# Eight-core four-layer residual block: the front stage's kernel stores, base linear and convolution banks in another order

### Which function is being tuned?

```python
# cut to what matters
def L0(u, ..., length):                      # S4D: a long convolution
    K = 2 * Re(einsum('hn,hnl->hl', Ct, exp(dtA * arange(512))))   # a kernel for each of 32 channels
    y = irfft(rfft(u, 1024) * rfft(K, 1024))[..., :512] + u * D[:, None]
    return y * (arange(512) < length)        # causal convolution over 512, masked
def L1(x, ids, ...):                         # linear 512 -> 512 with a rank-16 adapter for each batch row
    return x @ base_weight.T + base_bias + (x @ A[ids].T) @ B[ids].T
def L2(x, ..., block_table, seqlens):        # q, k, v projections, rmsnorm, rope, paged attention
    ...                                      # 32 query heads, 8 key heads, 512 cached keys + 32 new, then Wo
def L3(x, weights, condition):               # 32 -> 32 channel mix chosen by condition
    return einsum('bct,bcd->bdt', x, weights[condition])
x = x + L0(x); x = x + L1(x); x = x + L2(x); x = x + L3(x)
```

### Which lines change?

The diff changes the front stage alone, in these places:

- the second half's kernel stores are all issued by ScalarE, between its later work; SyncE issues none of them;
- the second 1 MB projection weight is loaded by SyncE behind the Toeplitz loads, no longer by ScalarE at the start;
- VectorE leaves the first half's kernels in the middle of the second half's angles;
- GpSimd does the rope angles ahead of adding the identity to the base weight, and ScalarE's rope Sin comes ahead of its spreads;
- the last convolution group has a PSUM bank of its own, and `x1` is finished and transposed in parts of groups 0-3, 4-6 and 7;
- TensorE does the first half's base linear in pieces between the last convolutions and transposes.

```diff
-    pc = [bank[2 + k] for k in range(2)]
+    conv_out = [bank[2 + g // LC] if g < NG - 1 else bank[1] for g in range(NG)]
+    conv_out = [b[:, P * (g % LC):P * (g % LC + 1)] for g, b in enumerate(conv_out)]
+    pc = [bank[2][:], bank[3][:, 0:(LC - 1) * P], conv_out[NG - 1]]
+    CONV_PARTS = (0, 4), (4, 7), (7, 8)
...
     # SyncE
         for g in range(NG // 2):
             load_toep(g)
-        store_kernels(sp, 1, 0)
         sp.wait_ge(k_stored[1], 64)
         for g in range(NG // 2, NG):
             load_toep(g)
+        for n in range(1, EARLY):
+            sp.dma_start(m.wqkv[:, n * LC * L:(n + 1) * LC * L], io["wqkv"][n]).then_inc(m.w_in[n], 16)
...
     # GpSimd
-        pool.wait_ge(lora_in, 32)
-        pool.wait_ge(ident_in, 16)
-        for c in range(LC):
-            square = wb[:, c, P * c:P * (c + 1)]
-            tt(square, square, m.ident[:], ALU.add).then_inc(wb_ready, 1)
...
         ts(rc, rc, PI_IN, -PI_IN, ALU.min, ALU.max).then_inc(rope_angle, 1)
 
+        pool.wait_ge(lora_in, 32)
+        pool.wait_ge(ident_in, 16)
+        for c in range(LC):
+            square = wb[:, c, P * c:P * (c + 1)]
+            tt(square, square, m.ident[:], ALU.add).then_inc(wb_ready, 1)
...
     # ScalarE
-        for n in range(EARLY):
-            act.dma_start(m.wqkv[:, n * LC * L:(n + 1) * LC * L], io["wqkv"][n]).then_inc(m.w_in[n], 16)
+        act.dma_start(m.wqkv[:, 0:LC * L], io["wqkv"][0]).then_inc(m.w_in[0], 16)
...
-        for f in range(2):
+
+        def waves(f):
+
             act.wait_ge(angle_ready, 2 * f + 2)
             act.activation(trig[:, f], red[:, f], ACT.Sin).then_inc(trig_ready, 1)
+
+        waves(0)
         store_kernels(act, 0, 1)
-        store_kernels(act, 1, 1)
+        waves(1)
+        for j in range(2):
+            store_kernels(act, 1, j)
...
+        act.wait_ge(rope_angle, 1)
+        act.activation(rope_t, rope_r, ACT.Sin).then_inc(rope_trig, 1)
         spread(ACT_SPREADS[0])
         act.wait_ge(at_turned, 1)
         act.activation(a_t.rearrange("p c n -> p (c n)"), p_at[:], ACT.Copy).then_inc(at_ready, 1)
+        spread(ACT_SPREADS[1])
         leave_x1t(0)
-        spread(ACT_SPREADS[1])
-        act.wait_ge(rope_angle, 1)
-        act.activation(rope_t, rope_r, ACT.Sin).then_inc(rope_trig, 1)
         leave_x1t(1)
...
     # VectorE
-        def angles(f):
+        def turns(f):
             ...
             link(stt(out=r, in0=t, scalar=-TWO_PI_HI, in1=a, op0=ALU.mult, op1=ALU.add))
+
+        def angles(f):
+
+            t, r = red[:, f, 0], red[:, f, 1]
             link(stt(out=r, in0=t, scalar=-TWO_PI_LO, in1=r, op0=ALU.mult, op1=ALU.add))
...
+        turns(0)
         angles(0)
         over_a()
         weights(0)
+        turns(1)
+        leave_kernels(0)
         angles(1)
-        leave_kernels(0)
         weights(1)
         leave_kernels(1)
...
-        def finish_x1(k):
+        def finish_x1(part):
+
+            lo, hi = CONV_PARTS[part]
+            dve.wait_ge(conv_done, hi)
             ...
-        for g in range(NG // 2):
+        for g in range(NG // 2 + 1):
             if by_dve(g):
                 spread(g)
...
         finish_x1(0)
-        spread(4)
-        mask_h(0)
         spread(6)
         spread(7)
         finish_x1(1)
+        mask_h(0)
+        finish_x1(2)
         add_bias(0)
         mask_h(1)
         add_bias(1)
...
     # TensorE
-        for g in range(NG // 2):
+        for g in range(NG // 2 + 1):
             convolve(g)
         turn_x1(0)
+        convolve(5)
         adapters(0)
-        for g in range(NG // 2, NG):
-            convolve(g)
-        base(0)
+        convolve(6)
+        base(0, range(0, 2))
+        convolve(7)
         turn_x1(1)
+        base(0, range(2, 3))
+        turn_x1(2)
+        base(0, range(3, 4))
         adapt(0)
         adapters(1)
-        base(1)
+        base(1, range(LC))
+        turn_x2(0)
         adapt(1)
-        turn_x2(0)
         turn_x2(1)
```

More of the change, by code:

```diff
@@ L455, in vector @@
         weights(0)
+        turns(1)
+        leave_kernels(0)
         angles(1)
-        leave_kernels(0)
         weights(1)
         leave_kernels(1)
-        def finish_x1(k):
[L463 to L467, removed]
+        def finish_x1(part):
+            lo, hi = CONV_PARTS[part]
+            dve.wait_ge(conv_done, hi)
+            y = m.x2[:].rearrange("p t (g l) -> p (t g) l", l=P)[:, lo:hi]
+            link(tt(y, pc[part].rearrange("p (g l) -> p g l", l=P), wide(keep, [P, hi - lo, P], 1), ALU.mult))
+            tt(x1[:, lo:hi], x1[:, lo:hi], y, ALU.add).then_inc(x1_ready, 1)
         def mask_h(k):
@@ L518, in convolve @@
             pe.wait_ge(spread[by_dve(g)], sum(by_dve(n) == by_dve(g) for n in range(g + 1)))
-            out = pc[g // (NG // 2)][:, P * (g % (NG // 2)):P * (g % (NG // 2) + 1)]
+            out = conv_out[g]
             for lag in range(LC):
@@ L526, in convolve, with turn_x1 @@
             last.then_inc(conv_done, 1)
-        def turn_x1(k):
-            pe.wait_ge(x1_ready, k + 1)
-            if k == 0:
+        def turn_x1(part):
+            lo, hi = CONV_PARTS[part]
+            pe.wait_ge(x1_ready, part + 1)
+            if part == 0:
                 pe.wait_ge(krow_ready, 2)
-            for g in range(NG // 2):
-                last = pe.transpose(p_x1t[k][:, P * g:P * (g + 1)], x1[:, NG // 2 * k + g], m.ident[:])
-            last.then_inc(x1_turned, 1)
+            for g in range(lo, hi):
+                last = pe.transpose(p_x1t[g // LC][:, P * (g % LC):P * (g % LC + 1)], x1[:, g], m.ident[:])
+            if hi % LC == 0:
+                last.then_inc(x1_turned, 1)
         rows_of = lambda k, c: x1t[:, k, c].rearrange("p b q -> p (b q)")
@@ L547, in adapters, with base @@
             last.then_inc(h_done, 1)
-        def base(k):
+        def base(k, chunks):
             pe.wait_ge(wb_ready, LC)
-            for c in range(LC):
+            for c in chunks:
                 pe.matmul(pz[k][:], rows_of(k, c), wb[:, c], start=(c == 0), stop=False)
```

### Where does the old version spend its time?

One profiled execution on the slowest core, in us unless ns is written; L12 is line 12 of the kernel. 1 busy time (PEld: TensorE's weight loads), 2 busy tenths in 40 slices (PEclk: granted clock), 3 DMA queues, 4 the chain that ended last, 5 costly groups with the idle time before them and its releaser, 6 DMA issues.

```text
span 408.3 us, 6064 instructions; the slowest of 8 cores (398.1 to 408.3 us)
## 1 busy us (share of the span) xinstructions
PE 359.4 (88%) x2020; PEld 241.6 (59%) x2020; DVE 197.5 (48%) x582; ACT 185.1 (45%) x543; POOL 147.8 (36%) x263
## 2 busy tenths in 40 slices
PE   0124759999999999999999999999999879999996
PEld 0123544445444444477777777777777668777773
DVE  5942422245455463467666767676676734002001
ACT  3102020156988887455665666566666625000000
POOL 6273062066656535076445362627170000000000
PEclk9999999999999999999999999999999989999999
DMA  7958677999884511415504142332329980000000
GB/s 176 303 129 191 115 151 211 285 305 295 284 291 142 210 42 30 177 11 197 192 15 166 45 126 81 107 101 60 148 96 288 312 335 2 0 0 26 1 0 26
DMA packets 22144, 57.90 MB, mean 142 GB/s; under 512 B 2433, under 2 KB 11458, under 8 KB 19554
## 3 DMA queue, kind: packets, MB, share of 16 engines
q1 hardware_dynamic: 15906, 35.96, 30.1%
q0 software_dynamic: 5600, 19.43, 14.0%
q10 hardware_dynamic: 608, 2.13, 1.8%
HBM read 56.91 MB, written 0.61 MB: 141 GB/s over the span
## 4 chain that ended last, share of the span: by engine, by line
PE 47%; DMA 6%; POOL 2%; issue 1%; DVE 1%; POOLq 1%; ACT 0%
PE bank L848 14%; PE bank L834 12%; PE bank L810 11%; DMA wqkv<-in_v_rows,v_idx 6%; PE bank L819 6%; PE bank L836 3%; PE bank L820 1%; POOL keys L709 1%; PE bank L790 1%; PE bank L856 0%; POOL wqkv L691 0%; PE bank L798 0%; POOLq L1093 0%; POOLq L704 0%; ACT sm_t L927 0%
## 5 line engine op out<-in xcount | busy, mean ns | idle before, releaser
L765 PE MATMUL bank<-wqkv,keys 128*128 128x512 f32 x192 | 86.1, 593 | 0.6 <-ACT keys L367 0.6
L834 PE MATMUL bank<-pt_t,wqkv 128*128 128x128 f32 x512 | 68.7, 278 | 4.7 <-DMA wqkv<-in_v_rows,v_idx 4.7
L810 PE MATMUL bank<-keys,q 128*128 128x512 f32 x128 | 66.5, 603 | 0.0
L834 PEld LDWEIGHTS bank<-pt_t,wqkv 128*128 128x128 f32 x512 | 63.0, 194 | 5.8 <-issue 5.0
L927 ACT ACTIVATE sm_t<-sm_t,nm_t 128x544 f32<-128x544 f32 x64 | 47.9, 748 | 38.4 <-DVE nm_t L1009 38.1
L935 ACT ACTIVATE pt_t<-bank 128x512 f32<-128x512 f32 x64 | 37.7, 589 | 59.1 <-PE bank L820 58.8
L709 POOL COPY keys<-wqkv 128x256 f32 x112 | 43.1, 434 | 56.6 <-issue 56.6
L765 PEld LDWEIGHTS bank<-wqkv,keys 128*128 128x128 f32 x192 | 34.8, 190 | 36.2 <-issue 36.2
L848 PE MATMUL bank<-wqkv,q 128*128 128x512 f32 x128 | 55.6, 595 | 0.0
L819 PEld LDWEIGHTS bank<-ident,sm_t 128*128 128x128 f32 x256 | 31.7, 141 | 34.4 <-issue 31.6
L1004 DVE CUSTOM_DVE_ANT_0 sm_t<-bank,rope,fmax_t 128x512 f32<-128x512 f32 x64 | 47.6, 744 | 5.5 <-PE bank L810 5.3
(11 more groups left out here) (153 smaller groups left out, 438.7 us busy)
## 6 DMA issues: line engine op xcount, KB each, us to landing
wqkv<-in_wqkv SPq DMA_DIRECT2D x10, 1024.0 KB, 6.4
wqkv<-in_k_pages SPq DMA_DIRECT2D x8, 1024.0 KB, 11.0
wqkv<-in_wo SPq DMA_DIRECT2D x8, 1024.0 KB, 23.0
q<-kpad SPq DMA_DIRECT2D x4, 576.0 KB, 10.0
wqkv<-kpad SPq DMA_DIRECT2D x4, 576.0 KB, 11.2
wqkv<-in_wqkv ACTq DMA_DIRECT2D x2, 1024.0 KB, 12.8
wqkv<-in_wb_t SPq DMA_DIRECT2D x1, 1024.0 KB, 16.4
keys<-in_xr SPq DMA_DIRECT2D x1, 512.0 KB, 5.7
```

Of the source, the lines that this page charges most:

```text
L765: last = pe.matmul(pJ[u % len(pJ)].rearrange("p g d -> p (g d)"), m.x2t[:, t, c], weights[:, n % W_RING, c], start=(c == 0), stop=(c == LC ...
L810: pe.matmul(pS[i % 2][:], q_of(b, g), kg[b % K_RING][:, :, g], start=True, stop=True).then_inc(scored, 1)
L834: pe.matmul(out, vg[:, b % 2, c, D * g:D * (g + 1)], pt[:, j, P * c:P * (c + 1)], start=(c == 0), stop=False)
```

### What were the times without the change?

| | before |
|---|---|
| time, lowest of three executions | 409.74 us |
| profiled execution: its own time | 410.09 us |
| its span, slowest core (core 6) | 408.3 us (cores 398.1 to 408.3) |
| busy, share of the span: PE, VectorE, ScalarE, GpSimd | 88%, 48%, 45%, 36% |

### Did it help?

Change in run time: -0.75%.

The changed kernel takes 407.59 us (median of 7, lowest 406.64) against 410.42 us for the kernel before (median of 7, lowest 409.74): a ratio of 0.9925, 95% interval 0.9904 to 0.9946, some 3.1 us less. Single executions of most kernels here were disturbed (up to 469.8 us; of the profiled ones only that of the kernel with two more VectorE instructions, at 417.27 us): the ratios leave these out, the medians do not. The forecast was 403.0 us, range 399.0 to 406.5: the way was right, the size was less than half of it.

What follows compares the result with a forecast made beforehand. The prediction took the front stage's own chain up to 76.27 us, then nearly pauseless TensorE, as the bound; 4.7 us (second half's start) + 2 us (tail) = 6.7 us off 409.7 us gave 403.0 us, range 399.0 to 406.5.

Steps and rivals of the forecast that it cites:

- The second half's start: Front stage: the second half's Toeplitz loads start at 36.8 us, where SyncE's wait had ended at 41.51; 4.7 us sooner.
- The stores on their own queue: SyncE's two second-half stores wait behind four Toeplitz loads; ScalarE issues all four in about 2.3 us, landing in 6.4 us.
- The sooner first loads: The first four Toeplitz loads start 4 to 5 us before 25.89 us, with 1 MB less ahead of the first stores.
- The second kernel set: Second half's kernels on VectorE: ready near 28.1 us instead of 27.3, about 0.8 us later.
- The tail: Behind the last convolution: two of four base products leave the end, 1.8 to 2.9 us; a wait costs 0.6; net 2.
- The end moves with the first projection: From 76.27 us TensorE works almost without a pause, so the end moves by as much as that start does.
- the way to slower that the prediction named: GpSimd's rope work slows both kernel sets by several us; ScalarE's stores land as late as now: 412 us.

### Why the prediction had the way right and the size wrong

The main cause of the measured 3.1 us is a part of the change to which the prediction gave no term of its own: the second 1 MB projection weight no longer travels ahead of the stores of the first half's convolution kernels. With that move alone, on the kernel before, the time fell by 2.4 us (ratio 0.9942, 0.9921 to 0.9964); with everything changed but that, the ratio was 0.9998 (0.9966 to 1.003). Two of these four stores are on SyncE's queue and two on ScalarE's, where the weight had been, and both pairs became free when it went: issued near 20 us in both kernels, all four were through by 22.49 us instead of 25.89 on core 6. Issuing them sooner was not enough: with everything changed but the weight, SyncE's were issued at 18.45 us on that core instead of 20.09, and the loads that wait for them began at 25.30 us in the mean of the cores, against 25.57 before.

The forecast summed 6.7 us: 4.7 us from a sooner start of the second half's Toeplitz loads, because its kernel stores no longer stand behind the first half's loads on SyncE's queue, and 2 us from a shorter tail on TensorE. That it had the way right is in part luck: the move of the stores, on which the 4.7 us rested, gained nothing that can be measured.

- **The second half's start, the step that failed.** It was set at 36.8 us, with 6.4 us for four stores to land on ScalarE's queue. On core 6, for which it was worked out, it came at 40.64; in the mean of the cores it came 2.8 us sooner than before (38.14 against 40.90), not 4.7. The 6.4 us was the median of two unlike pairs of stores in the kernel before. Looks at the two stretches by themselves, 17 to 21 us and 25 to 29 us, part them:

```profile
kpad<-wqkv ACTq DMA_DIRECT2D x2, 8.0 KB, 4.4
```

```profile
kpad<-wqkv ACTq DMA_DIRECT2D x2, 8.0 KB, 8.4
```

  The first pair, of the first half, was issued before any Toeplitz load; only the second travels beside them. What stood ahead of it sets its price: ScalarE issued it from 27.38 us on, when most of the first half's four loads were out (25.89 to 28.89), and SyncE's pair, issued from 28.93 on behind all four, took 11.6 us. On core 0 ScalarE issued the same pair at 26.51 us, just ahead of the loads at 27.23:

```profile
kpad<-wqkv ACTq DMA_DIRECT2D x2, 8.0 KB, 1.5
```

  In the changed kernel all four stores are issued behind all four loads, and the loads that wait for them started 9.6 us after the last issue; with only two loads ahead, through near 32 us, it was 2.5 us.
- **The stores on their own queue.** The prediction took SyncE's queue order, two stores behind four loads, for what held them. It was not: with two of the four put back on SyncE's queue behind those loads the ratio was 0.9917 (0.9895 to 0.9938), as good as the change itself, and the second half's loads started at 37.29 us in the mean, against 38.14. Issued behind the four loads, the stores end about with them on either queue. The Trainium skill states on its page DMA: Bandwidth & Descriptors, in the section Issuing engines are not separate DMA queues, that DMAs of all issuing engines run on the same 16 DMA engines and interleave. These traces agree: by 37.29 and 38.14 us, splitting the stores over two queues gained and lost nothing that can be measured.
- **The sooner first loads.** The first half's four Toeplitz loads were to start 4 to 5 us sooner; in the mean it was 2.8 us (22.76 against 25.57). The prediction used this only to have the loads out of the stores' way. It was what set the second half's start, which came sooner by the same 2.8 us; with the weight moved alone the two were 2.6 us each.
- **The second kernel set.** The second half's kernels were to leave VectorE 0.8 us later; it was 1.3 us in the mean and 2.0 us on the slowest core. It costs nothing that shows, as the stores end with the first loads.
- **The tail.** Forecast 2 us; from the spread of the last tile (its copy to the other 64 partitions) to the first projection it took 14.48 us instead of 15.93, 1.45 us less in the mean. This term was nearly right. Cores differ here with TensorE's clock: the first base linear, 5.77 us in the forecast, took 5.84 us on core 0 of the kernel before, most of it at a granted clock of 0.50, and 3.70 us on core 2 at 1.00; the whole way took 17.86 and 14.57 us. After the change, on core 7 at 1.00, it took 13.33 us.
- **The end moves with the first projection.** The prediction assumed this one for one, as TensorE hardly pauses from there on. The first projection came 3.67 us sooner in the mean, the end of the span only 2.5 us: the main phase, attention and mix, grew by 1.15 us. All but 0.1 us of that lies between the first projection and the first load of the output weights, 224.5 us on every core before and 225.58 in the mean after. With two small VectorE instructions added to the kernel before, and nothing moved, VectorE stopped for 0.50 us at the same instruction as in the changed kernel (0.49), and six cores had the changed kernel's times to a tenth. So it hangs on how many instructions VectorE runs ahead, and the tail's new finishing step adds two. That fits the run in which only the tail was put back: its front stage lost 1.5 us, its way to the output weights was 224.5 us again on every core, and its ratio, 0.9943 (0.9922 to 0.9965), is only some 0.7 us from the change's own 0.9925 (0.9904 to 0.9946). TensorE's wait for VectorE's work at that step grew from 0.4 to 0.8 us on every core in both kernels, which is the loss of cores 0 to 3. The rest is on cores 4 to 7; cores 5 and 6 stop a second time (1.29 and 1.25 us in the changed kernel, 1.33 and 1.24 with the two instructions added). A stop does not cost wherever it falls: with the weight moved alone, VectorE on core 5 stopped six times, 2.5 us in all, and the way kept its 224.5 us.

What the stop is, no run shows; that VectorE waits for its own program there is the likeliest reading, and argued only. The Trainium skill's page Runtime: NRT & Kernel Launch, section Instruction fetch mechanics, says that a sequencer fetches its program in blocks of 256 instructions through a DMA queue of its own and that crossing a block is mostly hidden. If this is such a crossing, the measured 0.3 to 3.0 us by core were not hidden here. The traces have a transfer of a queue of the kind "instruction" close by: on core 0 it starts at 171.9 us in the kernel before, 1.1 us behind the start of the attention step, and at 166.3 us in the changed one, 0.6 us behind it. It starts after the stop is over, so the stop is no wait for its bytes, and the cause stays open.

Of the way to slower that the prediction named, one half came: the second half's stores on ScalarE's queue did land late, with the loads. The other did not: GpSimd's rope work ran beside VectorE's angles, but the first set of kernels left VectorE 1.7 us sooner in the mean (18.58 against 20.25), the second only 1.3 us later, not several.

### What carries over to other kernels?

Before costing a transfer by a row's median, part the row by what moved beside it: here one line with 6.4 us held pairs of 4.4 and 8.4 us, and the second pair took 1.5 us on a core where it left just ahead of the loads. A big early load on another queue can hold back a small store on the path; ask what each byte ahead of the first store is wanted for, and load late what is needed late. A gain in a front stage is only the end's gain if the later phase keeps its length, so compare both ends of that phase core by core.

### What did the runs show of the hardware that was not expected?

- Two instructions more on VectorE lengthened a phase some 100 us later by 0.3 to 1.6 us on six cores, by the same amounts in two kernels, in one of which no other engine's order was changed.
- Four stores of 8 KB were through 2.5 us after the last issue with two 576 KB loads ahead of them, and 9.6 us after it with four. Issued just ahead of the loads, such a pair took 1.5 us. Behind the loads they end about with them, on whichever queue they travel.
- The same convolution of 32 small matmuls took 1.94 us at a granted clock of 0.50 (the level of 1.2 GHz) and 1.08 us at 1.00 (2.4 GHz), a base linear of eight matmuls 5.84 us, most of it at 0.50, and 3.60 us at 1.00. So on core 0 of the kernel before, where TensorE had worked without a gap from 59.98 us when the clock rose between 66 and 66.5 us:

```profile
52.60:55.80 3.20, 1.33 (x41) 1.00 1.05 210
56.00:66.00 10.00, 7.95 (x69) 0.50 0.45 104
66.50:76.00 9.50, 8.85 (x35) 1.00 0.98 301
```

```profile
54.57 1.08 PE L522 MATMUL bank<-wqkv,new_v 128*32 128x128 f32 x32 [1.73 <-ACT wqkv L352]
...
59.98 1.94 PE L522 MATMUL bank<-q,new_v 128*32 128x128 f32 x32 [1.26 <-DVE q L337]
61.84 5.84 PE L552 MATMUL bank<-wqkv,new_k 128*128 128x512 f32 x8
...
69.80 3.60 PE L552 MATMUL bank<-wqkv,new_k 128*128 128x512 f32 x8
```

  The fields of the first three lines are the stretch, its length, TensorE's busy time (and instructions), the granted clock, the share of the DMA engines and GB/s. On core 6 of the changed kernel the pace changed in the same way between the convolutions at 56.13 and 60.03 us, after work without a gap from 52.26; that core's trace holds no record of the clock ahead of 58.3 us.
